# Decoding of 4-bit weights: six curves and twelve half-unit combinations in place of seven squares and sixteen, with ScalarE a unit ahead and the context values projected first

## The chip, the cores and the metric

The kernel runs on one core of one Trainium2 chip. The metric is the device time of one execution in microseconds (us); lower is better. The core's engines named below are TensorE (PE: matrix products; the page calls its weight loads PEld), VectorE (DVE), ScalarE (ACT), GpSimd (POOL) and SyncE (SP), whose queue issues nearly all transfers.

## What is computed

Two layers on 512 tokens of width 512 (2 batches of 256), with a context of 2 x 512 rows. Layer norms carry no weights here.

```python
x = x + fake_quant(layernorm(x)) @ fake_quant(ctx)            # per batch, 8 bits
Wg, Wu, Wd = (NF4_CODE[q] * absmax_of_its_64_block for q in (gate_q, up_q, down_q))
h = layernorm(x);  x = x + (silu(h @ Wg.T) * (h @ Wu.T)) @ Wd.T     # hidden size 1792
q, k, v = projections of layernorm(x) and, for k and v, of ctx and layernorm(x)
x = x + softmax(rms(q) @ rms(k).T / sqrt(128)) @ v @ Wo       # 32 heads, 8 key heads
x = x + mixture_of_experts(layernorm(x)) + shared_expert(layernorm(x))
```

NF4_CODE is a table of 16 numbers from -1 to 1. The change is in how the kernel evaluates it for a code q between 0 and 15 (an int32), in the second of these four steps.

## The kernel before, in words

The hidden size of 1792 is cut into 14 units of 128. A unit's weights are 128 x 1536 codes (512 columns each for gate, up and down), decoded in place of being looked up. The decoder takes a polynomial of degree 15 as a product: (code - 7) times absmax (line 1045), then seven times "times (square + constant)" (line 1054). ScalarE makes the seven squares of a unit, each one instruction of 128x1536 (`squares`, line 438); VectorE does the 16 multiplications in halves of 128x768 (`apply_factor`). Two square buffers are used in turn, so square f waits until VectorE has done factor f-2. Code, absmax and weight buffers are double (`code_buf`, `absmax_buf`, `w0`).

TensorE multiplies decoded weights as f32 (`gate_up` line 710, `down` line 717) and in the gaps projects the values and keys of the eight context tiles of 128 rows for the third step, which don't depend on the second. These are products in f16 parts, three for one (`product`, line 662: 24 instructions for a tile's values, 24 for its keys). ScalarE copies the high part out of PSUM (`values_hi`, `copy_keys`, `keys_hi`, with `norm_keys` and `activate_gate` beside them), VectorE the low part (`values_lo` line 1124, `keys_lo` line 1139), and the key norms (`key_rms` line 1128 and 12 small instructions after it; `activate` line 1119).

All orders are written by hand. Each engine runs its own program, and semaphores tie them. A function `pair(i)` stands in each of three programs: it holds two units and one context tile, and a loop repeats it. Before, `pair(i)` on VectorE decodes unit 2i then unit 2i+1, with the values of tile i and keys of tile i-1; on TensorE it multiplies units 2i and 2i+1 and projects tile i+1. On the SP queue `load_unit` (lines 305 and 307) issues a unit's codes (768 KB) and then its absmax rows, two transfers of 384 KB that repeat one row over 64 partitions each. It waits until ScalarE has made all squares of the unit two before.

Ahead of the loop lie the quantised product of the first step (lines 1074 to 1103), two layer norms (bn_stats line 1020 to the scaling line 1032), the splitting of context, value and key weights into f16 parts (lines 1108 and 1112), and tile 0's projections. Behind the loop lie the sum into the residual (line 1195), a layer norm, its transposition (line 677), the keys and values of the kernel's own four token tiles (48 instructions of line 662 and 8 of line 733 each), and then attention and the experts, which the change doesn't touch.

## Time and profile before

| | us |
|---|---|
| three executions | 1055.94, 1060.32, 1064.32 |
| median | 1060.32 |
| the profiled execution, its own time | 1055.5 |
| its span, from first to last instruction | 1053.1 |
| what lies around the span | 2.4 |

The profile is of one execution on the one core, with a mean granted TensorE clock of 0.969 of full speed. The page gives busy time for each engine over the whole span, which is a mean over four stages with different limits. The opening, up to the first unit's multiplication, ends at 74 us; the paired units run from there to 311.7 us; the kernel's own keys and values follow to about 400 us; then attention to 900 us and the experts.

### The profile page before, as it was taken

Reading aid. Unit: us, or ns where it says so; the run is one execution under the profiler, and the core shown is the slowest. Engines: PE = TensorE matmul, PEld = TensorE weight load, DVE = VectorE, ACT = ScalarE, POOL = GpSimd, SP = SyncE. Lnnn points to the kernel's source line nnn. Section 1 sums busy time; section 2 is a strip of 40 time slices with the busy share of each in tenths; the row PEclk is TensorE's granted clock in tenths of the full one; section 3 lists DMA queues with packets and bytes.
Section 4 is the critical chain, followed back from the end, with each engine's and each line's share of the span. In section 5 each row is a group of like instructions: output and inputs, shape, how many; then the busy total and the mean of one; then the engine's idle time right before and its main releaser. Section 6 shows DMA issues by size and latency. Waiting matters only on the chain.

```text
span 1053.1 us, 14607 instructions
## 1 busy us (share of the span) xinstructions
PE 924.0 (88%) x4247; PEld 449.0 (43%) x4248; DVE 831.1 (79%) x1497; ACT 644.4 (61%) x910; POOL 216.8 (21%) x146
## 2 busy tenths in 40 slices
PE   1269998998897997899999999999999886899998
PEld 1134443443343454445454544545454433344443
DVE  6999999999986455587878788787878866777676
ACT  5458777777863556776667676767766842433331
POOL 0000000000000002544444444444444630000000
PEclk9679999999998998999999999999999998999999
DMA  7622423223210102977677766677568880223211
GB/s 261 219 60 60 120 60 105 74 73 106 60 33 7 61 1 31 192 130 157 138 153 155 148 126 157 130 163 145 120 114 160 189 221 8 91 91 114 95 30 40
DMA packets 221586, 115.83 MB, mean 110 GB/s; under 512 B 203632, under 2 KB 203632, under 8 KB 221552
## 3 DMA queue, kind: packets, MB, share of 16 engines
q1 hardware_dynamic: 221552, 115.41, 45.9%
q8 instruction: 17, 0.28, 0.1%
q14 instruction: 17, 0.14, 0.0%
HBM read 64.01 MB, written 1.05 MB: 62 GB/s over the span
## 4 chain that ended last, share of the span: by engine, by line
issue 62%; POOL 18%; PE 15%; DVE 3%; ACT 1%; DMA 0%; POOLq 0%; SPq 0%; DVEq 0%; ACTq 0%
POOL arena L406 18%; PE psum L662 15%; ACT arena L412 1%; DMA arena<-wo 0%; DVE arena L1368 0%; POOLq L405 0%; DVE arena L1289 0%; DVE bn L1020 0%; DVE arena L1374 0%; SPq L344 0%; DVE arena L1294 0%; DVE arena L1412 0%; DVE arena L1032 0%; DVE arena L1378 0%; ACT arena L644 0%
## 5 line engine op out<-in xcount | busy, mean ns | idle before, releaser
L662 PE MATMUL psum<-arena 128*128 128x512 f16 x2640 | 606.5, 383 | 65.8 <-DVE arena L1112 19.4
L662 PEld LDWEIGHTS psum<-arena 128*128 128x128 f16 (+1 forms) x2640 | 255.0, 98 | 388.9 <-issue 87.4
L406 POOL TENSOR_TENSOR arena<-arena 128x768 f16<-128x768 f32 x128 | 215.3, 1682 | 640.7 <-ACT arena L412 640.7
L412 ACT ACTIVATE arena<-arena 128x768 f16<-128x768 f32 (+2 forms) x212 | 193.0, 925 | 91.9 <-DVE arena L1374 68.8
L609 ACT ACTIVATE arena<-psum,neg_max,rq_now 128x768 f32<-128x768 f32 x128 | 126.7, 990 | 116.7 <-DVE neg_max L1271 114.2
L438 ACT ACTIVATE arena<-arena,factor_b 128x1536 f32<-128x1536 int32 x98 | 153.9, 1572 | 71.2 <-DVE arena L1054 69.4
L1054 DVE SCALAR_TENSOR_TENSOR arena<-arena 128x768 f32<-128x768 f32 x196 | 175.8, 952 | 1.7 <-ACT arena L438 1.2
L1262 DVE TENSOR_REDUCE row_max<-psum 128x1 f32<-128x768 f32 x128 | 122.1, 954 | 67.5 <-PE psum L865 67.3
L864 PE MATMUL psum<-arena 128*128 (+1 forms) x384 | 133.4, 383 | 2.7 <-ACT arena L609 2.6
L710 PE MATMUL psum<-arena 128*128 128x512 f32 x224 | 102.0, 609 | 11.6 <-DVE arena L1172 8.2
L412 ACT ACTIVATE arena<-psum 128x512 f32 (+3 forms) x126 | 71.5, 584 | 66.1 <-PE psum L662 45.3
L865 PE MATMUL psum<-arena 128*128 (+1 forms) x384 | 105.4, 275 | 0.0
L1289 DVE SCALAR_TENSOR_TENSOR arena<-psum,inv_sum,arena 128x512 f32<-128x512 f32 x128 | 95.4, 746 | 10.2 <-PE psum L662 7.9
L710 PEld LDWEIGHTS psum<-arena 128*128 128x128 f32 x224 | 43.1, 195 | 64.4 <-issue 57.0
L717 PE MATMUL psum<-arena 128*128 128x512 f32 x112 | 54.8, 635 | 12.6 <-DVE arena L1119 12.6
L1294 DVE SCALAR_TENSOR_TENSOR arena<-arena 128x1536 f16<-128x1536 f32 x20 | 35.6, 1780 | 37.2 <-ACT arena L412 37.2
L864 PEld LDWEIGHTS psum<-arena 128*128 (+1 forms) x384 | 40.3, 105 | 47.0 <-ACT arena L609 4.9
L1368 DVE SCALAR_TENSOR_TENSOR arena<-psum,combine,arena 128x512 f32<-128x512 f32 x80 | 54.3, 743 | 0.0
L865 PEld LDWEIGHTS psum<-arena 128*128 (+1 forms) x384 | 37.7, 98 | 14.4 <-issue 0.3
L717 PEld LDWEIGHTS psum<-arena 128*128 128x128 f32 x112 | 21.5, 200 | 38.1 <-issue 22.1
L808 PEld LDWEIGHTS psum<-ones,arena 128*128 128x128 f32 x256 | 34.4, 196 | 4.7
L1216 DVE SCALAR_TENSOR_TENSOR arena<-arena 128x1024 f16<-128x1024 f32 x16 | 20.1, 1256 | 14.6 <-ACT arena L412 14.6
(118 smaller groups left out, 600.5 us busy)
## 6 DMA issues: line engine op xcount, KB each, us to landing
arena<-experts SPq DMA_DIRECT2D x20, 768.0 KB, 4.4
arena<-codes SPq DMA_DIRECT2D x14, 768.0 KB, 5.0
arena<-absmax SPq DMA_DIRECT2D x28, 384.0 KB, 6.9
arena<-wq SPq DMA_DIRECT2D x8, 1024.0 KB, 6.1
arena<-wo SPq DMA_DIRECT2D x16, 512.0 KB, 4.7
arena<-ctx SPq DMA_DIRECT2D x2, 1024.0 KB, 11.6
arena<-ctx_t SPq DMA_DIRECT2D x1, 2048.0 KB, 17.5
arena<-wv SPq DMA_DIRECT2D x1, 2048.0 KB, 21.9
```

The costliest lines, as they stand in the source:

```text
L406: pool.tensor_tensor(lo, probs[n % 2], hi, ALU.subtract).then_inc(probs_split, 1)
L412: nc.scalar.activation(o, i, ACT.Copy, scale=scale).then_inc(done, 1)
L438: nc.scalar.activation(square_buf[(NF * b + f) % 2], code_buf[b], ACT.Square, scale=0.25, bias=factor_b[:, f:f + 1]).then_inc(squares_read ...
L609: nc.scalar.activation(probs[n % 2], SCORE[n % 2], ACT.Exp, scale=rq_now[:, h * TT + s:h * TT + s + 1], bias=neg_max[:, n % 4:n % 4 + 1], ...
L662: m = nc.tensor.matmul(o, lhs(a, k), rhs(b, k), start=first and n == 0, stop=last and n == total - 1)
L710: m = nc.tensor.matmul(o, w0[b][:, c + k * P:c + (k + 1) * P], xnT32[:, k, :], start=k == 0, stop=k == KD - 1)
L717: m = nc.tensor.matmul(DOWN[t], h0[b][:, t * P:(t + 1) * P], w0[b][:, 2 * D:3 * D], start=first, stop=True, skip_group_check=True)
L864: nc.tensor.matmul(o[:, 0:CTX], q, key_head(KTc[kb], g, b * CTX, CTX), start=p == 0, stop=p == parts - 1)
L865: m = nc.tensor.matmul(o[:, CTX:KEYS], q, key_head(KTl[kb], g, b * (KEYS - CTX), KEYS - CTX), start=p == 0, stop=p == parts - 1)
L1054: vec.scalar_tensor_tensor(w0[b][:, r], square_buf[(NF * b + f) % 2][:, r], NF4_FACTORS[f][1], w0[b][:, r], ALU.add, ALU.mult)\
L1262: m = step.did(vec.tensor_reduce(row_max[:, c], SCORE[n % 2], AX, ALU.max))
L1289: vec.scalar_tensor_tensor(x_res[:, s, :], PROJ[h % 2], inv_sum[:, c:c + 1], x_res[:, s, :], ALU.mult, ALU.add)\
```

## The change

The table of 16 is taken with another polynomial. ScalarE makes six curves of a unit (five squares and one absolute value), each of 128x1536, three of which (aa, b1, b0) take another curve as input. VectorE combines them in six terms, each in two halves of 128x768; the absmax rows are needed only by the last term. The buffers of the curves (`a_buf`, `bend_buf`, `aa_buf`, `b1_buf`, `acc_buf`) and that of absmax are single, the code and weight buffers stay double. In the core of the diff below the pieces come in the order SP queue, ScalarE, TensorE, VectorE; CURVE_ORDER is a, aa, b, bend, b1, b0.

```diff
...
-NF = len(NF4_FACTORS)
+CURVE_ORDER = tuple(CURVES)
+FIRST_ORDER = ("a", "bend", "aa", "b", "b1", "b0")
+TERMS = 6
...
-        absmax_buf = [place(172, (UNIT,)), place(178, (UNIT,))]
-        square_buf = [place(184, (UNIT,)), place(190, (UNIT,))]
+        absmax_buf = place(172, (UNIT,))
+        a_buf, bend_buf, aa_buf, b1_buf = place(178, (UNIT,)), place(184, (UNIT,)), place(190, (UNIT,)), place(198, (UNIT,))
+        acc_buf = place(112, (UNIT,))
...
-            def load_unit(i, b):
+            def load_codes(i, b):
                 u = 2 * i + b
-                wait_past(sp, squares_ready, NF * (u - 1))
+                wait_past(sp, curves_ready, NC * (u - 1))
+                sp.dma_start(code_buf[b], codes[bass.ds(u, 1), :, :].rearrange("a p n -> p (a n)")).then_inc(codes_loaded[b], 16)
+            def load_absmax(u):
+                wait_past(sp, terms_combined, 2 * TERMS * u)
...
             with sp.Fori(1, ITER) as i:
                 for b in range(2):
-                    load_unit(i, b)
+                    load_absmax(2 * i + b - 1)
+                    load_codes(i, b)
+            load_absmax(UNITS - 1)
...
+            def curves(i, b, which):
+                source = {"a": code_buf[b], "b": code_buf[b], "bend": code_buf[b], "aa": a_buf, "b1": acc, "b0": acc}
+                target = {"a": a_buf, "b": acc, "bend": bend_buf, "aa": aa_buf, "b1": b1_buf, "b0": acc}
+                last_reader = {"a": 1, "aa": 2, "b": 3, "bend": 4, "b1": 5}
...
+                    if name in last_reader and (not isinstance(u, int) or u > 0):
+                        act.wait_ge(terms_combined, 2 * TERMS * (u - 1) + 2 * last_reader[name])
...
+            def pair(i, last=False):
+                activate_gate(2 * i)
+                    curves(i + 1, 0, range(0, 5 if with_keys else 2))
+                    copy_keys(i - 1)
+                    curves(i + 1, 0, range(5 if with_keys else 2, NC))
+                activate_gate(2 * i + 1)
+                    norm_keys(i - 1)
+                    curves(i + 1, 1, range(0, 2))
+                    keys_hi(i - 1, ctx_keys(0, i - 1), (KV0, KV1))
+                    curves(i + 1, 1, range(2, NC))
...
             def pair(i):
                 gate_up(2 * i, 0)
-                project_values(i + 1, ctx_rows(i + 1), (KV0, KV1), 0)
+                    project_keys(i - 1, ctx_rows(i - 1))
                 down(2 * i, 0)
-                project_values(i + 1, ctx_rows(i + 1), (KV0, KV1), 1)
                 gate_up(2 * i + 1, 1)
-                transpose_keys(i, (KV0, KV1))
+                    transpose_keys(i - 1, (KV0, KV1))
                 down(2 * i + 1, 1)
-                project_keys(i + 1, ctx_rows(i + 1))
...
+            def combine_term(i, b, d):
+                    (bend_buf, bend_buf, BEND_FLOOR, a_buf, ALU.max, ALU.add, "bend"),
+                    (bend_buf, aa_buf, AA_FLOOR, bend_buf, ALU.max, ALU.add, "aa"),
+                    (w, b1_buf, B1_SHIFT, acc, ALU.add, ALU.mult, "b0"),
+                    (w, bend_buf, SUM_SHIFT, w, ALU.add, ALU.mult, None),
+                    (w, b1_buf, B1_FLOOR, w, ALU.max, ALU.add, None),
+                    (w, w, LAST_SHIFT, absmax_buf, ALU.add, ALU.mult, None))[d]
```

On VectorE `pair(i)` now combines unit 2i+1 (six terms, with `activate(2i)` behind the fourth) and then unit 2i+2 (first term, half of `key_rms(i-1)`, second term, the rest of it, third and fourth, `activate(2i+1)`, fifth, `keys_lo(i-1)`, sixth). ScalarE works on the curves of units 2i+2 and 2i+3 meanwhile. The values of context tiles 0 to 5 are projected ahead of the loop and those of tiles 6 and 7 in pair 0, and the keys of tiles 6 and 7 behind the loop. In the opening, constants come before the first layer norm, and the order of loads is x, quant, context transposed, value weights, context rows, key weights, and only then the first codes.

On the SP queue, the loop before (a turn is two units):

```order
L305 ISA
L305 DMA arena<-codes 128x1536
L307 ISA
L307 DMA arena<-absmax 64x1536
L307 ISA
L307 DMA arena<-absmax 64x1536
L72 REGISTER_ALU
```

The same queue now, where line 321 is `load_absmax` and line 314 `load_codes`:

```order
L321 ISA
L321 DMA arena<-absmax 64x1536
L321 ISA
L321 DMA arena<-absmax 64x1536
L75 REGISTER_ALU
L314 ISA
L314 DMA arena<-codes 128x1536
```

The absmax rows of unit u-1, with their wait for VectorE, now stand ahead of the codes of unit u.

On ScalarE, the last part of the loop's turn before, the second unit's squares (line 438) with the key copies (412, 458) and the gate's activation (443) between them:

```order
L438 ACTIVATE arena<-arena,factor_b 128x1536
L412 ACTIVATE arena<-psum 128x512 x2
L458 ACTIVATE arena<-arena 128x1024
L72 ISA
L438 ACTIVATE arena<-arena,factor_b 128x1536
L443 ACTIVATE arena<-psum 128x512
```

The corresponding part now, with the curves on line 480: after the key copies (429, 500) comes curve b0 of unit 2i+2, the gate (485) and the key norm (506), then curves a and aa of unit 2i+3 and the keys' high part (512):

```order
L500 ACTIVATE arena<-arena 128x1024
L480 ACTIVATE arena<-arena,curve_b 128x1536
L484 REGISTER_ALU
L485 ACTIVATE arena<-psum 128x512
L506 ACTIVATE arena<-arena,k_r 128x128 x8
L471 ISA
L480 ACTIVATE arena<-arena,curve_b 128x1536
L471 REGISTER_ALU
L476 ISA
L480 ACTIVATE arena<-arena,curve_b 128x1536
L512 ISA
```

The key norm and the keys' high part now stand around the first two curves of the next unit, in a queue that VectorE's terms wait for.

## Rows read from the trace of the kernel before

**Rows 1.** The page, part 1: busy time, share of the span, instructions.
```profile
PE 924.0 (88%) x4247; PEld 449.0 (43%) x4248; DVE 831.1 (79%) x1497; ACT 644.4 (61%) x910; POOL 216.8 (21%) x146
```
**Rows 2.** Windows: us, busy of PE, PEld, DVE, ACT, POOL; clock; DMA share; GB/s.
```profile
145.10:182.10 37.00, 34.01 (x106) 15.10 (x104) 34.96 (x52) 28.96 (x31) 0.00 (x0) 0.95 0.30 86
```
**Rows 3.** Waits between 100 and 310 us: total, times, longest.
```profile
ACT arena L438 <- DVE arena L1054: 43.4, 38, 2.0
```
**Rows 4.** By source line: min/median/max ns, first and last start us.
```profile
L438 ACT ACTIVATE arena<-arena,factor_b x98: 1557/1575/1582, 20.6 to 307.0; 128x1536 f32<-128x1536 int32 x98
L1054 DVE SCALAR_TENSOR_TENSOR arena<-arena x196: 946/952/960, 25.3 to 310.7; 128x768 f32<-128x768 f32 x196
L1045 DVE SCALAR_TENSOR_TENSOR arena<-arena x28: 948/951/959, 23.6 to 294.2; 128x768 f32<-128x768 int32 x28
```
**Rows 5.** Timeline of one pair of units: start us, us, engine, line.
```profile
108.46 1.83 DVE L1045 SCALAR_TENSOR_TENSOR arena<-arena 128x768 f32<-128x768 int32 x2
...
113.54 1.06 ACT L412 ACTIVATE arena<-psum 128x512 f32<-128x512 f32 x2
114.64 1.06 ACT L458 ACTIVATE arena<-arena 128x1024 f32<-128x1024 f32 x1
...
115.73 1.22 DVE L1128 TENSOR_REDUCE k_ss<-arena 128x8 f32<-128x1024 f32 x1 [0.23 <-ACT arena L458]
...
119.61 0.16 DVE L997 TENSOR_SCALAR k_r<-k_t 128x8 int32<-128x8 int32 x1
119.81 0.17 DVE L1001 SCALAR_TENSOR_TENSOR k_t<-k_r 128x8 f32<-128x8 f32 x1
...
127.87 2.44 ACT L464 ACTIVATE arena<-arena,k_r 128x128 f32<-128x128 f32 x8
...
147.37 7.03 PE L710 MATMUL psum<-arena 128*128 128x512 f32 x16
```
**Rows 6.** The same timeline: end of the pair, SP queue and products.
```profile
137.54 1.25 ACT L470 ACTIVATE arena<-psum,w_qk 128x512 f32 x2
...
140.29 1.40 DVE L1139 SCALAR_TENSOR_TENSOR arena<-psum,w_qk,arena 128x512 f32 x2
...
141.61 3.56 DVE L1054 SCALAR_TENSOR_TENSOR arena<-arena 128x768 f32<-128x768 f32 x4
142.15 0.35 SPq L305 DMA_DIRECT2D arena<-codes  x1
142.19 5.34 PE L662 MATMUL psum<-arena 128*128 128x512 f16 x24
142.68 1.15 SPq L307 DMA_DIRECT2D arena<-absmax  x2
...
145.08 1.82 DVE L1045 SCALAR_TENSOR_TENSOR arena<-arena 128x768 f32<-128x768 int32 x2
```
**Rows 7.** By source line 305 (codes), whole span: DMA issue to landing.
```profile
DMA to landing us min/median/max: 4.2/5.0/14.7
```
**Rows 8.** Windows of 1 us: the last with bytes issued at 142.15 (as Rows 2).
```profile
149.00:150.00 1.00, 1.00 (x4) 0.43 (x3) 1.00 (x2) 1.00 (x1) 0.00 (x0) 1.00 0.14 37
```
**Rows 9.** Timeline of the opening: product's end, layer norm, first projection.
```profile
27.06 0.28 DVE L1088 TENSOR_SCALAR row_term<-psum,qp 128x4 f32<-128x4 f32 x1
...
35.00 2.47 DVE L1020 BATCH_NORM_STATS2 bn<-arena 128x6 f32<-128x512 f32 x4
...
42.00 4.63 DVE L1108 TENSOR_TENSOR arena<-arena 128x1024 f16<-128x1024 f32 x4
...
51.32 12.73 PE L662 MATMUL psum<-arena 128*128 128x512 f16 x48 [19.44 <-DVE arena L1112]
```
**Rows 10.** Timeline behind the last unit: sum, transposition, own keys.
```profile
323.44 2.48 DVE L1195 SCALAR_TENSOR_TENSOR arena<-psum,arena 128x512 f32<-128x512 f32 x4 [1.99 <-PE psum L717]
...
333.10 3.67 PE L677 MATMUL psum<-ident,arena 128*128 128x128 f32 x16 [4.52 <-DVE arena L1032]
...
352.01 10.52 PE L662 MATMUL psum<-arena 128*128 128x512 f16 x48
```

More of the change, by code:

```diff
@@ L432, in squares @@
                 u = 2 * i + b
-                for f in factors:
-                    if f == 0:
-                        act.wait_ge(codes_loaded[b], 16 * (i + 1))
-                    wait_past(act, factors_applied, 2 * (NF * u + f - 1))
-                    nc.scalar.activation(square_buf[(NF * b + f) % 2], code_buf[b], ACT.Square, scale=0.25,
-                                         bias=factor_b[:, f:f + 1]).then_inc(squares_ready, 1)
+                order = FIRST_ORDER if isinstance(u, int) and u == 0 else CURVE_ORDER
@@ L655, in _ @@
         def _(pe):
-            def product(o, lhs, rhs, ks, done=None, first=True, last=True, wait_for=lambda k: None):
-                n, total = 0, len(ks) * len(PARTS)
-                for k in ks:
-                    wait_for(k)
-                    for a, b in PARTS:
-                        m = nc.tensor.matmul(o, lhs(a, k), rhs(b, k), start=first and n == 0, stop=last and n == total - 1)
-                        n += 1
-                if done is not None:
-                    m.then_inc(done, 1)
             def transpose_ln(banks, normed, early=0, of=xn):
@@ L678, in transpose_ln, with product, project_values, ctx_rows @@
                     m.then_inc(ln_transposed, 1)
-            pe.wait_ge(consts_ready, 5 + NF)
+            def product(o, lhs, rhs, ks, done=None, first=True, last=True, wait_for=lambda k: None):
+                n, total = 0, len(ks) * len(PARTS)
+                for k in ks:
+                    wait_for(k)
+                    for a, b in PARTS:
+                        m = nc.tensor.matmul(o, lhs(a, k), rhs(b, k), start=first and n == 0, stop=last and n == total - 1)
+                        n += 1
+                if done is not None:
+                    m.then_inc(done, 1)
+            def project_values(z, src, banks):
+                for h in range(2):
+                    product(banks[h], src, lambda b, k: w_v[b][:, k, h * 512:(h + 1) * 512], range(KD), v_projected)
+            def ctx_rows(z):
+                return lambda a, k: ctxT[a][:, k, bass.ds(z * P, P)]
+            def project_ctx_values(z, read):
+                for done in (v_hi, v_split):
+                    wait_past(pe, done, 2 * read)
+                project_values(z, ctx_rows(z), VALUE_BANKS[z])
+            pe.wait_ge(consts_ready, 5 + NC)
             pe.wait_ge(x_quantised, 1)
@@ L1183, in _ @@
             PER_PAIR = 12
[L1184 removed]
+            with dve.Fori(2, ITER - 1) as i:
                 step.at((i - 2) * PER_PAIR + base)
```

392 lines of the change are left out of this document (219 added, 173 removed).

## The prediction

> **What bounds the kernel now.** I read the page's busy times first: VectorE is busy 79% of the span and TensorE 88% [rows 1]. Over a whole span that names no stage, so next come the windows of the part that the change rewrites. In one pair of units, 37.0 us, VectorE is busy for 34.96 us, TensorE for 34.01, ScalarE for 28.96 [rows 2]. Which of the first two is the limit is told by the waits: ScalarE waited for VectorE's factors 38 times, 43.4 us in all [rows 3], so VectorE leads and ScalarE follows it. Its work in a pair is 32 halves of 0.95 us [rows 4], which overlap a little, four in 3.56 [rows 6]; the rest is reductions, small instructions and low parts [rows 5, 6]. The scaling of a unit, line 1045, marks its start: unit 3 at 108.46, unit 5 at 145.08 [rows 5, 6], unit 13 at 293.3 (the last half starts at 294.2 [rows 4]). So five pairs took 184.8 us, 37.0 each.
>
> **The period of a pair after the change.** I call E the moment at which VectorE ends an even unit 2i. In pairs 1 to 5 VectorE loses 8 of 32 halves and the low parts of the values. If it never waited it would need 24 halves at 0.89 (21.4), the key reduction (1.2 [rows 5]), 12 small instructions at 0.2 (2.4 [rows 5]), the keys' low part (1.4 for two [rows 6]) and two activations of the size of one of these (1.4): 27.8 us, 9 less than now. TensorE needs two gate-and-up products (7.0 each [rows 5]), two down products of half that size (3.5 each), 24 instructions for keys (5.3 [rows 6]) and eight transposes (at most half of 3.67 [rows 10]): 28 us, so it isn't the bound either. ScalarE has 12 curves of 1.57 (18.9 [rows 4]) and 7.0 of copies, norms and gates [rows 5, 6]: 26 us. I take curves from f32 and the absolute value at the price of a square from codes; 128x1024 in f32 takes 1.06 [rows 5], which scales to 1.6, and the bounds are 1.4 and 1.7. The terms with max and add get the price of the factors, between which and the int32 form of line 1045 there is no difference [rows 4]. By busy time alone the period would be 28 to 29.
>
> But there is a new wait. The queue now issues absmax of unit u-1, which waits for VectorE to end unit u-2, and the codes of unit u behind it. So the codes of 2i+2 are asked for at E plus 0.15 plus two issues of 0.58 [rows 6], where before they were asked for when ScalarE had made its last square. How long they take behind two absmax transfers is not in the trace, as codes went first there. Bounds: codes take at least 4.2 us from their issue [rows 7], which gives 5.6 after E; with all three in flight the last bytes moved between 149 and 150, some 7.5 after the first issue at 142.15 [rows 6, 8], and a late landing would be 8.7. I take 7.7, as the same bytes move and the codes now stand last.
>
> The Trainium skill, page "DMA: Bandwidth & Descriptors", section "Queues, rings and completion order", says that each engine consumes descriptors in ring order but that a later transfer may finish before an earlier one. If the codes overtook the absmax rows their landing would be nearer 5.6, and the sum below 10 us smaller; by ring order it stays as it is.
>
> ScalarE's first curve of 2i+2, which apart from the codes needs only VectorE's first term (done at 1.8), thus starts at 7.8. Step by step, all after E: a ends 9.4, aa 11.1, b and bend 14.2. VectorE has ended unit 2i+1 at 0.6 + 10.7 (12 halves) + 0.7 (activation) = 12.0, and its next first term needs bend: it waits 2.3 us and runs 14.3 to 16.1. ScalarE goes on with b1 to 15.8, two key copies and the square to 17.9 [rows 5]. VectorE's reduction runs 18.0 to 19.2, five small ones to 20.2, second term 22.0, seven small ones 23.4. The key norm follows on ScalarE to 25.9 (2.44 [rows 5]), behind it in its queue curves a and aa of 2i+3 to 29.1, and the first half of the keys' high part to 29.7 (1.25 for two [rows 6]). VectorE has ended terms three to five and an activation at 29.4, takes the low part from 29.7 to 31.1 and the sixth term to 32.9. That is the next E. ScalarE still has b and bend of 2i+3 until 33.5, which is the 0.6 us used above. So the period is 25.2 plus the landing time, 32.9, and a pair saves 4.1, not 9. TensorE hides in it: gate and up 0.1 to 7.0, keys to 12.2, down to 15.6, gate and up to 22.5, transposes when the key norm ends at 26, down to 31. The cover for its gap of 3.5 us is the 2.3 that VectorE has to spare in the first half; without it the clock's loss would show.
>
> **The opening.** The first layer norm waits for the quant loads now, which lands it between 0 and 7 us later (before, the constants were made behind it, and it takes 7.0 from its first row to its last [rows 9]); I take 4. The context's quantising no longer stands ahead of x, so x is quantised at 21 as before. Splitting context and value weights takes 9.3 us on VectorE (42.00 to 51.32, where TensorE started [rows 9]), to 30.6; their loads come earlier than before and are no limit. TensorE projects tile 0 in 7.5 us, to 38.2: 24 instructions at 5.2 and 2.3 for a slow clock, as 48 took 12.73 in the opening and 10.52 later [rows 9, 10]. The product's epilogue, 7.9 us from line 1088 to the layer norm [rows 9], starts at 39.5 where it was 27.06, and the layer norm ends at 54.5 where it was 42.0. Twelve late, but the splitting that stood behind it is done. TensorE has projected tiles 1 and 2 by 54.1, transposes to 56.4, projects tile 3 to 61.5; VectorE takes its low part by 63.3 and four terms of 1.8 end unit 0 at 70.4. Low parts of tiles 4 and 5 (73.0, when ScalarE has copied them), the key weights' split (4.6, half of what the other two kinds took) and small ones end at 78.2, unit 1 (10.7 + 0.7 + 1.3 for tile 6) at 91. In unit 2 the values of tile 7 come out of TensorE behind gate and up at 103.1, their low part is done at 104.5 and the last term at 106.4, where before it was 108.46. Two gained; I allow 4 either way. ScalarE is held by the same values and unit 3 starts 4 late, which the wait for codes covers.
>
> **The sum.** Unit 2: -2.0. Five pairs at 4.1: -20.4 (unit 12 ends at 270.9). Unit 13 ends 12.0 later, 282.9, where VectorE ended it at 311.7: a further -6.3. Behind it something is given back: TensorE has the keys of tile 5 ahead of unit 12's down product, so gate and up of unit 13 start 3.4 late, and a down product and a key norm follow: the sum into the residual starts at 297.9 (323.44 [rows 10]), -25.5. The layer norm ends at 307.5, and the keys of tiles 6 and 7, 10.3 us of TensorE from 297.6, at 307.9 beside it; so the transposition starts at 308 (333.10 [rows 10]), -25. One more set of transposes in the first own tile costs 1.0, a warmer clock gives back as much: the second own tile starts at 327 (352.01 [rows 10]), -25. From there the code is the same. The profiled execution's own time, 1055.5 (1053.1 of span and 2.4 around it), becomes 1030.5. The median of the runs shown is 4.8 higher; on their scale it is 1060.3 - 25 = 1035.
>
> **The rivals.** A: the codes are no limit, because they land early or the steps between them and E have slack that I don't see; the period is then VectorE's work with the small waits, 29.3. For it speaks that codes landed in 5.0 at the median [rows 7], against it that they no longer stand first. Five times 3.6 more: 1017. B: codes overtake the absmax rows and land at 5.6, 2.1 less a pair: 1025. C, the other side: codes behind absmax take what they took at the longest, 14.7 [rows 7], and land at 16 after E. Each pair is then 41.2, longer than the 37.0 of now: 5 x 8.3 more, 1076. It turns the sign from a landing at 12.7. The 14.7 was in the opening with other megabytes ahead, so I hold it unlikely. D: TensorE's gap leaves it at the lower clock for a while, as after the idle stretch before 51.32, where the first instructions cost 2.3 us more [rows 9, 10]. Products late by 5 us, twice that, would use up VectorE's 2.3 to spare and add 3 to a pair: 1050. For it speaks the gap's size, against it that TensorE is free for 5 us of a pair anyway.
>
> **How the numbers follow.** The forecast (landing 6.5 to 8.7, opening within 4) 0.57, with 1027 to 1043 as its own range; A 0.12; B 0.15; C 0.05; D 0.11. The range takes in A and D with 3 us below A's time: 1014 to 1050. A measurement of this kernel tells about 1%, 10.6 us. Faster by more than that, below 1049.7: the forecast, A, B and a quarter of D, 0.87. Within 1%: the rest of D, 0.08. Slower: C, 0.05.
>
> **What would show it.** Right: line 480 on ScalarE waiting some 4 us for the codes' transfer once a pair; pairs of about 33 us; codes landing 6 to 7 us after their issue; unit 2 ending near 106; the transposition near 308; the same distances as before from the second own tile on. Wrong: pairs of 29 with no wait for a transfer (A), of 37 and more (C), a granted clock well below 1 in the loop and VectorE waiting for TensorE (D), a start of unit 3 later than 114, which would put my working of the opening at fault, or absolute values that take other than 1.57.

## The result, and the profile after the change

| | us |
|---|---|
| before, taken together with it: four executions, median | 1055.94 to 1064.32, 1059.11 |
| changed: four executions, median | 1027.18 to 1034.06, 1030.31 |
| ratio, 95% interval | 0.9725, 0.9671 to 0.9779 |
| changed, the profiled execution and its span | 1027.18, 1025.2 |

The kernel is faster by 2.7%, 28.8 us of the median. The forecast was 1035.0, a gain of 25; the interval of the ratio is a gain of 23 to 35, which holds both. The page of the changed kernel, busy time and share of the span of each engine, as [rows 1]:

```profile
PE 923.2 (90%) x4248; PEld 450.2 (44%) x4248; DVE 780.4 (76%) x1441; ACT 622.1 (61%) x896; POOL 216.3 (21%) x145
```

TensorE's work is the same as before to 1 us. VectorE lost 50.7 us and ScalarE 22.3, and the span shrank by 27.9. So about half of what VectorE lost is not in the time, and the windows, waits and timeline say where it stayed. Two pairs of units as windows (columns as in [rows 2]):

```profile
139.10:171.80 32.70, 28.78 (x81) 13.17 (x81) 26.96 (x42) 24.93 (x29) 0.00 (x0) 0.95 0.34 97
171.80:204.40 32.60, 29.06 (x81) 12.85 (x82) 27.09 (x42) 24.77 (x28) 0.00 (x0) 0.95 0.33 97
```

A pair took 37.0 with VectorE busy for 34.96 of it [rows 2]. Now it takes 32.7 and VectorE is busy for 27.0: no engine fills the pair any more, and VectorE has 5.7 us of idle time in each. The waits between 110 and 290 us (total, times, longest) tell for what:

```profile
ACT arena L506 <- DVE k_r L1081: 16.3, 5, 3.5
ACT arena L480 <- DMA arena<-codes: 15.9, 5, 4.1
...
DVE arena L1131 <- ACT arena L480: 15.1, 6, 3.6
...
DVE k_ss L1207 <- ACT arena L500: 10.8, 6, 2.7
```

In [rows 3] ScalarE waited for VectorE, 38 times by 1.1 us. That row is gone. Now ScalarE waits for a transfer, five times by 3.2 us, and VectorE waits for ScalarE behind it. ScalarE's other long wait, line 506 for the key norm, comes behind these two in the same chain. By source line, the durations in ns (min/median/max) of ScalarE's curves and of VectorE's terms, against [rows 4]:

```profile
L480 ACT ACTIVATE arena<-arena,curve_b x84: 1554/1566/1586, 42.9 to 271.4; 128x1536 f32<-128x1536 int32 x42, 128x1536 f32<-128x1536 f32 x42
L1131 DVE SCALAR_TENSOR_TENSOR arena<-arena x168: 948/952/960, 57.2 to 280.4; 128x768 f32<-128x768 f32 x168
```

A curve from codes, a curve from f32 and the absolute value cost what a square cost (1.57 us), and a term with max and add what a factor cost (0.95). So the pair is longer than its work because the engines wait for each other, and not because an instruction costs more than was thought. Here is one pair in the timeline (start us, us, engine, line), with the end of unit 4 at 138.95:

```profile
139.10 1.15 SPq L321 DMA_DIRECT2D arena<-absmax  x2
...
139.29 7.04 DVE L1131 SCALAR_TENSOR_TENSOR arena<-arena 128x768 f32<-128x768 f32 x8 [0.36 <-ACT arena L480]
...
140.50 0.38 SPq L314 DMA_DIRECT2D arena<-codes  x1
...
142.72 0.60 ACT L485 ACTIVATE arena<-psum 128x512 f32<-128x512 f32 x1 [0.54 <-PE psum L777]
...
147.08 7.59 ACT L480 ACTIVATE arena<-arena,curve_b 128x1536 f32<-128x1536 int32 x5 [3.76 <-DMA arena<-codes]
...
153.23 1.83 DVE L1131 SCALAR_TENSOR_TENSOR arena<-arena 128x768 f32<-128x768 f32 x2 [2.83 <-ACT arena L480]
...
156.75 1.22 DVE L1207 TENSOR_REDUCE k_ss<-arena 128x8 f32<-128x1024 f32 x1 [1.69 <-ACT arena L500]
...
162.16 2.45 ACT L506 ACTIVATE arena<-arena,k_r 128x128 f32<-128x128 f32 x8 [3.36 <-DVE k_r L1081]
...
168.54 1.41 DVE L1218 SCALAR_TENSOR_TENSOR arena<-psum,w_qk,arena 128x512 f32 x2 [0.49 <-ACT arena L512]
...
171.86 1.15 SPq L321 DMA_DIRECT2D arena<-absmax  x2
```

Read it as a chain. VectorE ends unit 4. The queue issues two absmax transfers and then the codes of unit 6 (140.50), which land 6.4 later. ScalarE, done with everything else at 143.3, starts its five curves at 147.08. VectorE ends unit 5 at 150.4 and stands still until the fourth curve, stands still again for the key copies behind the fifth, and VectorE works through the rest of the pair without a pause of over 0.5 us. How long the codes took from issue to landing (line 314):

```profile
DMA to landing us min/median/max: 6.2/6.4/6.8
...
DMA to landing us min/median/max: 6.2/6.4/16.1
```

Before, they took 5.0 at the median [rows 7]. The first line is of the loop, the second of the whole span. Last, the places of the opening and of the end that the prediction gave times for (compare [rows 9] and [rows 10]):

```profile
11.14 2.46 DVE L1092 BATCH_NORM_STATS2 bn<-arena 128x6 f32<-128x512 f32 x4
...
31.62 6.96 PE L723 MATMUL psum<-arena 128*128 128x512 f16 x24 [7.22 <-DVE arena L1137]
...
39.85 0.27 DVE L1180 TENSOR_SCALAR row_term<-psum,qp 128x4 f32<-128x4 f32 x1
...
70.56 1.16 SPq L321 DMA_DIRECT2D arena<-absmax  x2
...
110.09 2.69 DVE L1131 SCALAR_TENSOR_TENSOR arena<-arena 128x768 f32<-128x768 f32 x3 [3.64 <-ACT arena L480]
...
297.17 2.48 DVE L1278 SCALAR_TENSOR_TENSOR arena<-psum,arena 128x512 f32<-128x512 f32 x4 [1.99 <-PE psum L784]
...
307.33 1.91 PE L713 MATMUL psum<-ident,arena 128*128 128x128 f32 x16
...
327.58 10.52 PE L723 MATMUL psum<-arena 128*128 128x512 f16 x48
```

The transposition, 333.10 before, starts at 307.33: 25.8 us of the 28.3 by which the two profiled executions differ are gained by then.

### The profile page after: what moved, and what is told of

Its sections match the earlier page's. It is cut to its first block, busy times and chain, and to the rows that moved or that the text cites. A ratio compares the mean times of both kernels' runs of the same rounds, so it can differ in the third digit from the quotient of the medians.

```text
span 1025.2 us, 14316 instructions
## 1 busy us (share of the span) xinstructions
PE 923.2 (90%) x4248; PEld 450.2 (44%) x4248; DVE 780.4 (76%) x1441; ACT 622.1 (61%) x896; POOL 216.3 (21%) x145
## 4 chain that ended last, share of the span: by engine, by line
issue 61%; POOL 19%; PE 15%; DVE 3%; ACT 1%; DMA 0%; POOLq 0%; SPq 0%; DVEq 0%; ACTq 0%
POOL arena L423 19%; PE psum L723 15%; ACT arena L429 1%; DMA arena<-wo 0%; DVE arena L1454 0%; POOLq L422 0%; DVE bn L1092 0%; DVE arena L1375 0%; DVE arena L1460 0%; SPq L361 0%; DVE arena L1380 0%; DVE arena L1498 0%; DVE arena L1104 0%; DVE arena L1464 0%; ACT arena L691 0%
## 5 line engine op out<-in xcount | busy, mean ns | idle before, releaser
L1131 DVE SCALAR_TENSOR_TENSOR arena<-arena 128x768 f32<-128x768 f32 x168 | 149.7, 953 | 15.8 <-ACT arena L480 15.1
L480 ACT ACTIVATE arena<-arena,curve_b 128x1536 f32<-128x1536 int32 (+1 forms) x84 | 127.7, 1567 | 19.4 <-DMA arena<-codes 15.9
L429 ACT ACTIVATE arena<-psum 128x512 f16<-128x512 f32 (+3 forms) x126 | 72.0, 585 | 91.9 <-PE psum L723 72.3
L506 ACT ACTIVATE arena<-arena,k_r 128x128 f32<-128x128 f32 x96 | 29.3, 390 | 17.4 <-DVE k_r L1081 17.4
L877 PEld LDWEIGHTS psum<-ones,arena 128*128 128x128 f32 x256 | 34.4, 195 | 4.6
## 6 DMA issues: line engine op xcount, KB each, us to landing
arena<-ctx SPq DMA_DIRECT2D x2, 1024.0 KB, 19.3
```

The costliest lines, as they stand in the source:

```text
L429: nc.scalar.activation(o, i, ACT.Copy, scale=scale).then_inc(done, 1)
L480: nc.scalar.activation(target[name], source[name], ACT.Abs if name == "bend" else ACT.Square, scale=CURVES[name][0], bias=curve_b[:, f:f + ...
L1131: vec.scalar_tensor_tensor(o[:, r], in0[:, r], scalar, in1[:, r], op0, op1).then_inc(terms_combined, 1)
```

## The experiments

In each table or sentence E is the moment at which VectorE ends an even unit. It is read from the issue of absmax (line 321), which waits for it and stands 0.15 behind it, in experiment 2 from the issue of the codes, and in experiment 3 from VectorE's own rows. "Changed" is the kernel after the change, and its pairs are 32.5, 32.8, 32.5, 33.1 and 32.5 (E at 106.5, 139.0, 171.7, 204.3, 237.3 and 269.8). Its profiled execution took 1027.2. Two kinds of number are used. The periods of single pairs repeat within some 0.2 us where the codes' transfer takes the same time, and follow that time where it doesn't (table in the next section). Whole times of single executions carry a spread of several us from a stage that no edit touches (below).

### 1. The codes ahead of the absmax rows

```diff
                 for b in range(2):
-                    load_absmax(2 * i + b - 1)
                     load_codes(i, b)
+                    load_absmax(2 * i + b - 1)
```

> On the queue the codes of unit u go ahead of the absmax rows of unit u-1, so they no longer wait for VectorE to end unit u-2. Theory (an even unit's codes land 8 us after E, the end of the unit two before it, and the pair is 25 us plus that): the wait of ScalarE for the codes, 3.8 us a pair, is gone. Then the gate's activation, which waits for the product, starts the curves at 4.4 after E, bend is done by 10.7, VectorE ends the odd unit at 12.0 and goes on; pairs of 29.5 in place of 32.7, five of them: 16 us less than the changed kernel, 1014. Rival (ScalarE's wait for codes is hidden, VectorE's own work and its waits for the key norm set the pair): pairs stay at 32.7 and the time at 1030.

Measured in three rounds: 1022.66 (four executions, 1019.30 to 1025.05), ratio 0.9661 (0.9623 to 0.9698). That lies between the two numbers. ScalarE's wait for the codes is gone from the waits, so the queue was the cause of it. The pairs were 31.4, 29.3, 31.0, 31.0 and 31.0: one at what was expected, the last three 1.7 longer. The first is 2.1 longer for another reason: in it VectorE waits 3.64 at the start of unit 3, as in the changed kernel, and early codes no longer cover that. The windows of the second and third pair differ in TensorE and its clock (third number from the end):

```profile
139.20:168.50 29.30, 27.21 (x81) 12.27 (x82) 26.93 (x42) 24.89 (x29) 0.00 (x0) 1.00 0.38 108
168.50:199.40 30.90, 28.83 (x81) 12.78 (x81) 26.89 (x41) 24.55 (x28) 0.00 (x0) 0.94 0.35 102
```

The timeline at the border of these two shows what came in between, and windows of 1 us the granted clock:

```profile
168.38 8.83 PE L777 MATMUL psum<-arena 128*128 128x512 f32 x16 [1.88 <-DVE arena L1131]
...
173.81 0.60 ACT L485 ACTIVATE arena<-psum 128x512 f32<-128x512 f32 x1 [2.47 <-PE psum L777]
...
177.32 0.69 DVE L1203 SCALAR_TENSOR_TENSOR arena<-psum,arena 128x512 f32<-128x512 f32 x1 [1.84 <-PE psum L777]
```
```profile
168.00:169.00 1.00, 0.62 (x2) 0.38 (x3) 0.89 (x2) 1.00 (x2) 0.00 (x0) 1.00 0.00 0
169.00:170.00 1.00, 1.00 (x3) 0.32 (x2) 1.00 (x2) 1.00 (x2) 0.00 (x0) 0.73 0.34 74
170.00:171.00 1.00, 1.00 (x3) 0.41 (x2) 1.00 (x2) 1.00 (x1) 0.00 (x0) 0.50 0.98 289
```

TensorE stood still for 1.88 us before the pair, because it waits for VectorE's sixth term. Right behind that its granted clock fell from 1.00 to 0.50 of full speed, which is its lower level of 1.2 GHz, and stayed there until 173. The product of gate and up took 8.83 in place of 7.13, and VectorE, at 177.32, stood waiting for it. It is what the prediction's rival D described, a pause of TensorE, the lower clock behind it and VectorE waiting for the late product, at 1.7 us a pair in place of 3. But it is another pause than the one that D named (see "Rival D" below). It doesn't bite while the codes are late, and takes a part of the gain as soon as they are not.

### 2. Codes ahead of the absmax rows, but asked for at the same moment

Experiment 1 changes two things, the place in the queue and the moment of asking. Here the codes still wait for E, so only the place differs from the changed kernel.

```diff
-                wait_past(sp, curves_ready, NC * (u - 1))
+                wait_past(sp, terms_combined, 2 * TERMS * (u - 1))
...
-                    load_absmax(2 * i + b - 1)
                     load_codes(i, b)
+                    load_absmax(2 * i + b - 1)
```

> Codes ahead of absmax, but both still wait for VectorE to end unit u-2, so that only the place in the queue changes. Theory (landing sets the pair until another limit comes): codes are issued 0.15 after E and land as before the change, 4.7 to 5.3 later, at 5.3 after E in place of 8.1. Pairs of 29.9 where the granted clock stays up, and of 31.0, as in e1_codes_first, where TensorE's idle end of a pair brings it down; at least 8 us less than the changed kernel up to the transposition. Rival (the three transfers share the engines, so the codes land at 7 to 8 in any order): pairs stay at 32.5.

Measured once: 1018.61. The pairs were 31.35 (the first, with the wait of unit 3 as in experiment 1), 30.0, 29.8, 30.0 and 30.0, and the transposition started at 296.36, 11.0 ahead of the changed kernel's. The codes' landing in the loop (the changed kernel's was 6.2/6.4/6.8), and the first curve:

```profile
DMA to landing us min/median/max: 4.3/5.0/5.1
```
```profile
144.49 7.58 ACT L480 ACTIVATE arena<-arena,curve_b 128x1536 f32<-128x1536 int32 x5 [1.02 <-DMA arena<-codes]
```

E was 139.1, so the curves started 5.4 behind it. In the changed kernel they started 8.1 behind it. The landing is 2.7 earlier and this pair 2.7 shorter, one for one; the pairs behind it are 2.5 to 3.0 shorter. The place in the queue alone is worth that. TensorE paused for 1.6 to 1.7 us before each pair here and its granted clock stayed at 1.00, so its pairs are shorter than the 31.0 of experiment 1, although its codes were asked for later.

### 3. The queue held until the next unit's first term

```diff
-                wait_past(sp, terms_combined, 2 * TERMS * u)
+                wait_past(sp, terms_combined, 2 * TERMS * u + 2 if not isinstance(u, int) or u > 0 else 0)
```

> Absmax rows, and the codes behind them, wait for one term more of VectorE: two halves and the wait ahead of them, 2.2 us later. Theory: the landing passes one to one into five pairs, 5 x 2.2 = 11, plus 2 in the opening where the third unit's codes land after they are wanted: 1043. Rival (the landing is covered): less than 3 us, 1030 to 1033.

Measured in three rounds: 1049.99 (five executions, 1045.83 to 1054.21), ratio 0.9924 (0.9884 to 0.9963). The pairs were 38.9, 35.0, 34.4, 34.5 and 36.0. The middle three are 1.4 to 2.2 longer than the changed kernel's, where 2.2 was expected. In the pair from 153.5, ScalarE's first curve started 10.35 behind E and had waited longer:

```profile
163.88 3.18 ACT L480 ACTIVATE arena<-arena,curve_b 128x1536 f32<-128x1536 int32 x2 [5.96 <-DMA arena<-codes]
```

24.6 and 10.35 make 34.95, as 24.6 and 8.1 make the changed kernel's 32.7 and 24.6 and 5.4 the 30.0 of experiment 2. So three runs lie on one line: the period is 24.6 plus the moment behind E at which the codes have come and the curves start. The transposition started at 330.81, 23.5 late, where 13 was expected. 8.2 of it was there at the end of unit 2, where I had put 2: the wait also held the loads of the first units, where nothing covers it. Another 6.4 is the first pair, in which the queue waits for the first term of unit 3 and that term waits 3.64 itself, and the other four pairs make 9.0. The last of them is 36.0 because its codes took 7.7 from their issue, against 6.2 in the two before.

### 4 and 5. Extra work for VectorE, in one half of the pair or in the other

Two reductions are added, 1.8 us of VectorE a pair that compute nothing that is used: in experiment 4 behind the activation of the even unit (while ScalarE waits for the codes), in experiment 5 behind that of the odd unit.

```diff
+                def extra():
+                    vec.tensor_reduce(extra_out[:, 0:2], x_res[:, 0:2, :], AX, ALU.add)
+                    vec.tensor_reduce(extra_out[:, 2:3], x_res[:, 2, :], AX, ALU.add)
...
                         activate(2 * i, 0)
+                        extra()
```

and in experiment 5, with the same function:

```diff
                         activate(2 * i + 1, 1)
+                        if not last:
+                            extra()
```

> Two reductions of no use (128x1024 and 128x512, 1.85 us by the profile's 1.22 for 128x1024) are added to VectorE in each odd unit, behind the activation. Theory: VectorE has 2.3 us to spare there while it waits for the codes' curve, so the five pairs stay at 32.7; only pair 0 takes 1.9. Total 0 to 3 us more. Rival (VectorE's work sets the pair): 1.85 more in every pair, 13 in all.

> The same two reductions in each even unit, behind its activation. Theory: there VectorE has only the 0.3 to 0.5 us that it waits for the keys' high part, so each of the five pairs gets 1.4 to 1.6 longer, 34.2, 7 to 8 us in all. Rival (ScalarE's curves or the codes set the pair everywhere): no more than 2 us.

Measured once each: 1037.03 and 1048.98. In experiment 4 the three middle pairs took 32.5, 32.4 and 32.6, no longer than without the extra work, the first and last 33.7 and 34.0. In these two the codes took 7.7 and 7.8 us from their issue, against 6.1 to 6.3 in the middle three, so the length of all five is that of the landing and the extra work is in none. Why these transfers took longer stays open. The timeline shows VectorE's wait for the curve shrunk from 2.83 to 0.74:

```profile
183.65 1.21 DVE L1226 TENSOR_REDUCE extra_out<-arena 128x2 f32<-128x1024 f32 x1
184.78 0.68 DVE L1227 TENSOR_REDUCE extra_out<-arena 128x1 f32<-128x512 f32 x1
185.37 3.55 DVE L1132 SCALAR_TENSOR_TENSOR arena<-arena 128x768 f32<-128x768 f32 x4
189.66 1.83 DVE L1132 SCALAR_TENSOR_TENSOR arena<-arena 128x768 f32<-128x768 f32 x2 [0.74 <-ACT arena L481]
```

In experiment 5 the pairs took 34.6, 33.65, 33.65, 33.7 and 34.8, 1.4 us more on the mean. Here too the codes of the first and last pair took longer (7.4 and 7.5). At an equal landing the extra work cost 1.1 us a pair of its 1.8. The same instructions cost nothing in the first half of a pair, and over half of their length in the second. Busy time alone, 27.0 of 32.7, would have called both free.

Both whole times lie further up than was expected (0 to 3 and 7 to 8 us more). The transposition is 4.9 late in experiment 4, 3.2 of it by the start of the loop, and 8.8 in experiment 5. The rest of experiment 5's 21.8 over the changed kernel's profiled execution lies in stages that no edit touches, 8.7 of it in the attention (below).

### 6. ScalarE's order in the opening

The copy of tile 7's values, which waits for TensorE, goes behind the first two curves of unit 3 in place of ahead of them.

```diff
                     norm_keys(i - 1)
-                else:
-                    ctx_values_hi(7)
                 if not last:
                     curves(i + 1, 1, range(0, 2))
+                if not with_keys:
+                    ctx_values_hi(7)
```

> In pair 0 ScalarE makes curves a and aa of unit 3 before it copies the values of tile 7, not behind. Unit 3's first term then starts 3 us earlier, at 107. Theory: the time is set by the landing of unit 4's codes, which hangs on the end of unit 2, so nothing else moves: the transposition stays at 307 and the time within 2 us. Rival (the opening's stall of 3.6 us on VectorE counts): 3 us less at the transposition.

Measured once: 1029.2. Unit 3 ended at 119.6 in place of 121.2, though unit 2 had ended 1.5 later here than in the changed kernel. After that the codes were waited for as before: the pair took 32.5 as it did without the edit, with E at 140.5, and the transposition started at 308.47 (changed: 307.33). The 3.64 us for which VectorE waits at 110.09 are covered by the wait for the codes, as the forecast had it. They are covered only as long as that wait is there, as the first pair of experiments 1 and 2 shows.

### 7. Halves against whole units

```diff
-                for c in range(2):
-                    r = slice(c * HALF, (c + 1) * HALF)
...
+                vec.scalar_tensor_tensor(o, in0, scalar, in1, op0, op1).then_inc(terms_combined, 2)
```

> The changed kernel with each term as one instruction of 128x1536 in place of two halves. By the profile a 128x1536 of this kind takes 1.78 and two halves follow each other in 1.78 as well, but a whole term must wait for the end of the one before it, some 0.1 to 0.2 us, which the halves hide. Theory: 0.6 us more in an even unit, hidden in an odd one by the wait for codes; pairs of 33.2, 3 us in all. Rival (the instructions' fixed cost counts): 12 fewer instructions a unit at 0.05 to 0.1 each, 3 to 6 us less.

Measured once: 1033.23. The pairs were 32.4 to 32.7, the transposition at 308.57. A term of 128x1536 takes 1.755 us and two overlapping halves 1.78. So neither 33.2 nor the rival's 3 to 6 us less came: while the codes set the pair, the halves neither help nor cost what a measurement here can see.

### 8. What the context values in front are worth

The change took 24 products a pair out of TensorE's queue by projecting the values ahead of the loop. They can't be put back without the rest of the old program, so the load is put back instead: the 24 products for the keys run twice, into the same banks. This is extra work and leaves nothing out.

```diff
+                    for h in range(2):
+                        product((KV0, KV1)[h], ctx_rows(i - 1), lambda b, k: w_k[b][:, k, h * 512:(h + 1) * 512], range(KD))
                     project_keys(i - 1, ctx_rows(i - 1))
```

> The changed kernel, but each pair's 24 products for the key transposition are done a second time just ahead of themselves, into the same banks: TensorE gets back about the load that the values' projection was to the loop before. This is extra work and leaves nothing out. Theory (TensorE has some 5 us of slack a pair, but ScalarE's gate copy of the odd unit waits for it and stands ahead of work that VectorE needs): pairs of about 34.1 instead of 32.7, so about +1.4 a pair and +7 us in all, near 1035 to 1038. Rival (TensorE is wholly hidden at this load): pairs stay at 32.7 and the time moves by under 3 us.

Measured once: 1049.97. Four of five pairs took 34.3 to 34.4, 1.7 more than without (expected 1.4), and one 36.15. In all it cost 22.8 us where I had written 7. The transposition is 18.8 late; the parts of that are 1.7 by the start of the loop, 10.3 in the five pairs, and 6.9 in the last pair. The last I had forgotten: behind unit 12 nothing hides TensorE, so the 5.2 us of products count whole, and a product at the lower clock (8.83 from 281.91) adds 1.7. The rest of the 22.8 lies behind the transposition, in stages that no edit touches. The chain of the ordinary pairs was not the one that I named either:

```profile
196.12 0.60 ACT L429 ACTIVATE arena<-psum 128x512 f32<-128x512 f32 x1 [0.56 <-PE psum L723]
...
197.84 1.22 DVE L1209 TENSOR_REDUCE k_ss<-arena 128x8 f32<-128x1024 f32 x1 [2.37 <-ACT arena L500]
...
202.99 0.60 ACT L485 ACTIVATE arena<-psum 128x512 f32<-128x512 f32 x1 [3.72 <-PE psum L777]
...
203.49 2.43 ACT L506 ACTIVATE arena<-arena,k_r 128x128 f32<-128x128 f32 x8
```

The reduction of the keys starts 19.3 behind E in place of 17.8. 0.6 of that is ScalarE's copy waiting for the key products, the rest the curves' start, 8.9 behind E in this pair, whose codes took 7.2 to land. The gate copy of the odd unit does wait 3.72 for TensorE, as I had said, but the key norm behind it lost only some 0.3 us by it. And the pair of 36.15 began, as in experiment 1, with a pause of TensorE and a product at the lower clock. The last pair did too, while the one from 178.59 with the same pause did not:

```profile
142.44 8.83 PE L777 MATMUL psum<-arena 128*128 128x512 f32 x16 [1.92 <-DVE arena L1133]
...
178.59 7.13 PE L777 MATMUL psum<-arena 128*128 128x512 f32 x16 [1.88 <-DVE arena L1133]
...
281.91 8.83 PE L777 MATMUL psum<-arena 128*128 128x512 f32 x16 [1.86 <-DVE arena L1133]
```

### 9. A version from what was learned

The codes in front (experiment 1), the order of experiment 6 in the opening, and two edits that keep VectorE fed: the odd units take the curves in the order that has the bend second (FIRST_ORDER), with one curve in place of two ahead of the keys' high part, and the first six small instructions of the key norm no longer stand between the first and second term.

```diff
-                    load_absmax(2 * i + b - 1)
                     load_codes(i, b)
+                    load_absmax(2 * i + b - 1)
...
-                order = FIRST_ORDER if isinstance(u, int) and u == 0 else CURVE_ORDER
+                order = FIRST_ORDER if b == 1 or (isinstance(u, int) and u == 0) else CURVE_ORDER
...
                     norm_keys(i - 1)
+                if not last:
+                    curves(i + 1, 1, range(0, 1 if with_keys else 2))
+                if with_keys:
+                    keys_hi(i - 1, ctx_keys(0, i - 1), (KV0, KV1))
                 else:
                     ctx_values_hi(7)
                 if not last:
-                    curves(i + 1, 1, range(0, 2))
-                if with_keys:
-                    keys_hi(i - 1, ctx_keys(0, i - 1), (KV0, KV1))
-                if not last:
-                    curves(i + 1, 1, range(2, NC))
+                    curves(i + 1, 1, range(1 if with_keys else 2, NC))
...
-                    if d == 0:
-                        for _ in range(6):
-                            next(norm, None)
```

> Codes ahead of absmax with their own wait; tile 7's values behind unit 3's first two curves; odd units make their curves in the order a, bend, aa, b, b1, b0 with the keys' high part behind a; the key norm on VectorE in one piece behind the second term. Theory: the waits for codes (3.8 a pair), for bend at an even unit's end (0.4 to 0.6) and for the key square (1.7) go; what is left is VectorE's 27.8 and small waits, pairs of 28.6, with TensorE's 28 beside it, so that its idle ends are too short for the clock to fall. Unit 12 ends at 250, 20 us earlier than in the changed kernel: 1010. Rival: TensorE is the bound now (clock falls as in e1_codes_first), pairs of 31, 1020.

Measured in three rounds: 1007.39 (four executions, 1004.16 to 1008.82), ratio to the kernel before 0.9524 (0.9495 to 0.9553). The changed kernel's interval ends at 0.9671, so this version beats both. All five pairs of it are alike, the first too; one window, and the product at its start:

```profile
164.70:193.00 28.30, 27.21 (x81) 12.29 (x82) 26.82 (x42) 24.49 (x28) 0.00 (x0) 1.00 0.39 111
```
```profile
164.62 7.13 PE L777 MATMUL psum<-arena 128*128 128x512 f32 x16 [1.09 <-DVE arena L1131]
```

A pair takes 28.3, with TensorE busy for 27.2 and VectorE for 26.8, and the granted clock stays at 1.00, where TensorE pauses for 1.09 in place of 1.88. The transposition starts at 286.76. What each of the edits beside the codes' place gives was not tried by itself.

### 10. Experiment 8's added products on the version of experiment 9

> The same doubled key products on the kernel with the codes in front and the loads' term later (28.3 us a pair, VectorE 27 busy). Theory: there TensorE (27.2 busy a pair) becomes the bound with the added products, so pairs of 33 or more and +25 us or more, near 1032 to 1040. Rival (VectorE stays the bound, the added products fit into TensorE's gaps): under +1 us a pair, under +5 us in all, near 1010.

Measured once: 1041.6, 32.8 more than experiment 9's profiled execution and a little above the 1032 to 1040 expected. The pairs took 33.4 each, with 32.35 of TensorE:

```profile
173.60:207.00 33.40, 32.35 (x104) 14.59 (x104) 26.83 (x42) 24.59 (x28) 0.00 (x0) 1.00 0.32 94
```

That is 5.2 a pair, all of the added 5.2, so TensorE is the bound there. Five pairs make 26, the last pair 5, and the start was 1.3 earlier, which is the 29.7 by which the transposition is late. The same products cost 1.7 a pair beside late codes and 5.2 beside early ones: what the context values in front are worth depends on what else holds the pair. This counts the loop only. What their place in front costs the opening, where the product's epilogue comes 12.8 us later than it did (39.85 against 27.06 [rows 9]), was not tried by itself. Nor was the new polynomial without the new order, so how the 4.3 us by which a pair got shorter divide between the eight halves that VectorE lost and the values' projection stays open.

## Why the prediction came out as it did

**What bounds the loop: right, with the landing a little small.** The prediction's period is 25.2 plus the landing of the codes behind E, put at 7.7, or 25.1 plus the 7.8 at which the curves start: 32.9. Measured are 24.6 plus 8.1, 32.7 on the mean. The two terms were off by 0.5 and 0.3 in opposite directions, so that the sum came out nearer than its parts. Most of the 0.5 is there when the five curves are done: in a row they took 7.59, because neighbours overlap, and I had counted 8.0.

That the sum has the right shape, and not only the right result, is shown by the pairs in which the landing differed, by an edit or by itself. All times in us, "start" from E to the first curve:

| kernel, pair from | codes, issue to landing | start | pair | pair less start |
|---|---|---|---|---|
| changed, 139.0 | 6.4 | 8.1 | 32.8 | 24.6 |
| changed, 204.3 | 6.8 | 8.45 | 33.1 | 24.6 |
| experiment 2, 139.1 | 5.1 | 5.4 | 30.0 | 24.6 |
| experiment 3, 153.5 | 6.5 | 10.35 | 34.95 | 24.6 |
| experiment 3, 257.4 | 7.7 | 11.4 | 36.0 | 24.6 |
| experiment 4, 208.1 | 6.3 | 8.0 | 32.6 | 24.6 |
| experiment 4, 240.7 | 7.8 | 9.5 | 34.0 | 24.5 |
| experiment 5, 210.0 | 6.3 | 8.0 | 33.7 | 25.8 |
| experiment 5, 243.8 | 7.5 | 9.2 | 34.8 | 25.6 |

Only the extra work in the second half of the pair (experiment 5) changes the last column. (In a kernel's first pair, which holds the opening's unit 3, it is 0.2 less.)

**The queue.** I had reasoned that codes behind two absmax transfers land last of the three. They took 6.4 from their issue against 5.0 in front (experiment 2). The Trainium skill, page "DMA: Bandwidth & Descriptors", section "Queues, rings and completion order", says that descriptors are consumed in ring order though a later one may finish its write first. The trace agrees with the first half, and here nothing overtook. In the pair from 171.7 the absmax rows landed at most 5.1 behind issues at 171.9 and 172.5, and the codes, issued at 173.25, at 179.5. Rival B's landing of 5.6 was not seen until the codes stood first. Rival A (pairs of 29.3) was not seen in the changed kernel, and the second pair of experiment 1 shows that its 29.3 is what is left once the codes are early. Rival C's landing of 14.7 from the issue was never seen in the loop, where the longest of any kernel was 7.8.

**The cover.** I had written that the first half of a pair has 2.3 us to spare for VectorE. It waited 2.83 for the curve, and experiment 4 put 1.8 us there for nothing, while experiment 5 paid 1.1 of 1.8 in the other half.

**Rival D.** I had named a gap of 3.5 us in which TensorE waits for the key norm ahead of the transposes, and held its loss to be covered. Both came. The changed kernel in the pair from 139.0, where eight transposes take 1.04 and a down product 3.60 at full clock:

```profile
164.66 1.97 PE L796 MATMUL psum<-ident,arena 128*128 128x128 f32 x8 [3.06 <-ACT arena L506]
166.42 4.46 PE L784 MATMUL psum<-arena 128*128 128x512 f32 x8
```

From 165 to 168 the granted clock was 0.50, and TensorE lost 1.8 us. It still waited 0.85 for VectorE at the end of the pair, so here the loss is in no period. (Such pauses of 2.7 to 3.4 us stand in every pair and give the windows their 0.95.) What I did not see is the second pause, the one that experiment 1 lengthened to 1.88: it lies at the end of a pair, where no cover is left once the codes are early. My own steps had it, with TensorE done at 31 and the next product at 32.9. I gave D 0.11 as a thing that happens or not; in truth it is a second limit right behind the first. My number for experiment 1, 1014, left it out, and the run came out 9 later, of which it makes some 7.

**The opening.** Forecast and measured: first projection 30.6 and 31.62, its epilogue 39.5 and 39.85, end of unit 0 70.4 and 70.4, end of unit 2 106.4 and 106.5, wait in unit 3 4 and 3.64. The first projection is 1.0 late because the first layer norm is: it was to come 4 us later than before and came 5.1 later (11.14 against 6.02), and the 1.0 is gone again by the end of unit 0. The slow clock in the first projection was put at 2.3 by [rows 9, 10], which give 2.2; its 24 products took 6.96, 1.6 more than the 5.34 of later ones. In experiment 8, which leaves the opening alone, unit 2 ended 1.7 us later than here, so an exact match at 106.5 owes something to luck.

**The end.** Forecast and measured: last unit 282.9 and 281.4, sum into the residual 297.9 and 297.17, transposition 308 and 307.33, second own tile 327 and 327.58.

**The step that failed** is the last of the sum: "from there the code is the same", so -25 to the end. The own time fell by 28.3. The lead over the kernel before is 25.8 at the transposition, 24.5 at the first row maximum of attention, and 28.5 at the last: between these two lie 443.0 us before and 439.0 after, in the same code. The two rows of the changed kernel:

```profile
383.37 0.96 DVE L1348 TENSOR_REDUCE row_max<-psum 128x1 f32<-128x768 f32 x1 [3.91 <-PE psum L937]
...
822.39 0.96 DVE L1348 TENSOR_REDUCE row_max<-psum 128x1 f32<-128x768 f32 x1 [0.26 <-PE psum L937]
```

In the experiments the same distance was 441.2 to 447.7, with no relation to what was edited. So up to attention the gain was 24.5, half a us under the forecast, and the miss of 3.3 us comes in a stage whose code the change leaves alone. It is not shown to be a gain of the change: the 439.0 is the lowest of the twelve profiled executions, each of another kernel. It is also why whole times of single executions here can't tell a few us. What sets the distance stays open.

**Median.** The forecast of 1035.0 was 1060.3 - 25. Of the 4.7 by which the measured median lies lower, 1.2 is the median of before in the comparison (1059.1), 0.8 the stages up to the transposition, and the rest is not told from this spread.

## What to carry to other kernels

Write a loop's period as a chain from one event (here the end of an even unit) with the landing of a transfer as a term of it; then a run with the landing moved tests it at once. In a queue that waits in order, put the transfer with the nearest deadline first: the codes ahead of the absmax rows, asked for at the same moment, were worth 2.7 us a pair, though the busy times of VectorE and ScalarE did not change. A transfer's time is not a constant either: codes behind the same two transfers took 6.0 to 7.8 us, and each pair was as much longer as its codes were later. And when a wait goes, ask which engine is the next: TensorE, hidden while the codes were late, became the limit through its clock as soon as they were early, and by its work once 5.2 us of products were added.

## What the runs showed of the hardware that was not expected

- A pause of TensorE of under 2 us can bring its granted clock to the lower level for 3 to 4 us: in experiment 1 four pauses of 1.86 to 1.88 did (8.83 for a product of 7.13) and one of 1.59 did not, in experiment 8 one of 1.92 and one of 1.86 did and three of 1.85 to 1.88 did not. Longer ones do not always do it: in experiment 5 one pause of 2.81 was followed by a product of 8.83 (from 210.05) and another of 2.81 by one of 7.13 (from 243.79, clock 1.00). The length of the pause alone doesn't decide it.
- The 16 DMA engines are fully busy both when the absmax rows (one row repeated over 64 partitions) stand first and when the codes are left, but move less than two thirds as much in the first case. Two windows of the changed kernel, with share and GB/s at the end:

```profile
174.00:175.00 1.00, 1.00 (x4) 0.52 (x3) 1.00 (x2) 0.69 (x1) 0.00 (x0) 1.00 1.03 264
...
177.00:178.00 1.00, 1.00 (x4) 0.52 (x3) 1.00 (x3) 0.00 (x0) 0.00 (x0) 1.00 1.02 418
```

  The codes lose 1.4 us behind them from issue to landing (6.4 against 5.0), and with the two issues of 0.58 ahead of theirs that is about the 2.7 of experiment 2. What the same bytes cost as a plain transfer was not tried.
